# Cross-attention with feed-forward: VectorE's reciprocal, side jobs and TensorE's transposes take other places in the order

## The diff under test

On VectorE the normalisation of the step before is now issued, in every first group, after all jobs but LN and ahead of the LN jobs; before, it stood behind all jobs, and in steps with p = 2 behind `turned` too. The rounding of weights stands behind `turned` instead of ahead of it. Scales of weights 0 and 1 move from groups (12, 1) and (13, 1) to (11, 2) and (12, 2), their rounding from (12, 2) and (13, 2) to (12, 0) and (13, 0), with the load of the weights from (11, 2) to (11, 0). Token statistics 1 and 2 move from (12, 0) and (13, 2) to (12, 1) and (13, 1). In the job lists of the last two steps the output projection WO stands behind the weight transposes WT and the row transposes YT. The work itself is the same.

```diff
@@ phase_jobs
     if n == STEPS - 1:
-        out += [("YT", g, kt) for kt in range(DK)]
+        out = [("YT", g, kt) for kt in range(DK)] + out
...
-    return [("WT", i, j) for i, j in weights.get((n, g), [])] + out if n == STEPS - 1 else \
-        out + [("WT", i, j) for i, j in weights.get((n, g), [])]
+    return [("WT", i, j) for i, j in weights.get((n, g), [])] + out
@@
-W_SCALE = {(12, 1): 0, (13, 1): 1, (14, 1): 2}
-W_ROUND = {(12, 2): 0, (13, 2): 1, (14, 2): 2}
+W_SCALE = {(11, 2): 0, (12, 2): 1, (14, 1): 2}
+W_ROUND = {(12, 0): 0, (13, 0): 1, (14, 2): 2}
 Y_ROWS = {(14, 2): (0, 1), (15, 0): (2,)}
-TOKEN_STATS = {(11, 1): 0, (12, 0): 1, (13, 2): 2}
+TOKEN_STATS = {(11, 1): 0, (12, 1): 1, (13, 1): 2}
@@ sync
-                    if (n, g) == (11, 2):
+                    if (n, g) == (11, 0):
                         wait_ready(sp, ("LN", B - 1, 2, 1))
                         load_fw(0)
                         load_fw(1)
@@ vector
                     jobs = phase_jobs(n, g)
                     for k in jobs:
-                        job(k)
-                    if g == 0 and n and p != 2:
+                        if k[0] != "LN":
+                            job(k)
+                    if g == 0 and n:
                         norm_out(n - 1)
+                    for k in jobs:
+                        if k[0] == "LN":
+                            job(k)
                     if b + 1 < B and (p, g) in STATS_AT and g:
                         stats(b + 1, STATS_AT[p, g])
                     if (n, g) in W_SCALE:
                         block_scales(W_SCALE[n, g])
-                    if (n, g) in W_ROUND:
-                        round_weights(W_ROUND[n, g])
                     for k in jobs:
                         if k[0] == "K" and k[2] < 2:
                             turned(k[1], k[2])
+                    if (n, g) in W_ROUND:
+                        round_weights(W_ROUND[n, g])
                     if (n, g) in TOKEN_STATS:
                         token_stats(TOKEN_STATS[n, g])
-                    if g == 0 and n and p == 2:
-                        norm_out(n - 1)
                     if b + 1 < B and (p, g) in STATS_AT and not g:
                         stats(b + 1, STATS_AT[p, g])
@@ gpsimd
-                    if (n, g) == (14, 0):
+                    if (n, g) == (13, 2):
                         m = QT * (B - 1)
                         wait(pool, ts_done, B - 1)
                         carrier()
```

## The computation

```python
xn, ln = layer_norm(ctx, gamma_x, beta_x), layer_norm(norm(x), gamma_l, beta_l)
q = heads(ln @ Wq) * 64 ** -0.5                # 8 heads of 64
k = concat([rope(heads(xn @ Wk)), heads(ln @ Wk)])   # 1024 + 512 keys
v = concat([heads(xn @ Wv), heads(ln @ Wv)])
x = x + softmax(q @ k.T) @ v @ Wo
# feed-forward on y = norm(x)
def act_qdq(t): s = max(abs(t)) / 32767; return clip(round(t / s)) * s     # one scale for the whole tensor
def lpbq(w): s = max(abs(w in blocks of 32)) / 7; return clip(round(w / s), -8, 7) * s
y = act_qdq(y); up = act_qdq(y @ lpbq(w_up).T); gate = act_qdq(y @ lpbq(w_gate).T)
o = act_qdq(act_qdq(gate * qdq16(sigmoid(gate))) * up)
x = x + o @ lpbq(w_down).T
```

## Baseline

| | |
|---|---|
| median of three runs | 929.11 us (926.85 to 929.6) |
| the profiled execution's own time | 926.25 us |
| its span | 924.3 us |
| TensorE busy (matmul) | 817.0 us, 88% |
| VectorE busy | 676.7 us, 73% |
| GpSimd busy | 590.5 us, 64% |
| ScalarE busy | 482.1 us, 52% |

### Profiler output for the unedited kernel

How to read it: one execution, slowest core, us unless ns; L and a number is a source line. 1 busy time by engine, 2 the same in 40 slices (tenths; PEclk the granted TensorE clock), 3 DMA queues, 4 the chain that set the end, 5 groups by cost and what they waited for, 6 DMA issues and landing times. The chain is left out here.

```text
span 924.3 us, 12924 instructions
## 1 busy us (share of the span) xinstructions
PE 817.0 (88%) x4779; PEld 529.6 (57%) x4779; DVE 676.7 (73%) x783; ACT 482.1 (52%) x688; POOL 590.5 (64%) x349
## 2 busy tenths in 40 slices
PE   7799998999999989999998999999889869962088
PEld 4555655566555555655655565655545558752088
DVE  6855868766777687758757786878877475699975
ACT  5354565635355655544555635354438434798650
POOL 3569877677778676778878586789887600251300
PEclk9899999999999999999999999999999979995589
DMA  8110000001000100010000002000010000000002
GB/s 275 35 58 12 13 12 13 12 12 60 9 25 1 24 0 23 13 58 12 12 12 12 13 12 80 12 12 13 15 43 1 1 1 1 0 1 0 0 25 68
DMA packets 19405, 23.19 MB, mean 25 GB/s; under 512 B 3600, under 2 KB 13968, under 8 KB 19344
## 3 DMA queue, kind: packets, MB, share of 16 engines
q1 hardware_dynamic: 18112, 22.29, 8.3%
q10 hardware_dynamic: 1232, 0.07, 0.1%
HBM read 11.87 MB, written 2.10 MB: 15 GB/s over the span
## 5 line engine op out<-in xcount | busy, mean ns | idle before, releaser
L753 DVE TENSOR_REDUCE mx<-ring 128x2 f32<-128x1024 f32 x192 | 229.2, 1220 | 117.7 <-PE ring L457 117.7
L929 POOL TENSOR_TENSOR acc<-acc,prob 128x1024 f32<-128x1024 f32 x96 | 230.5, 2401 | 34.9 <-ACT prob L577 22.4
L577 ACT ACTIVATE prob<-ring 128x1024 f32<-128x1024 f32 x128 | 127.3, 1023 | 131.9 <-PE ring L478 131.9
L929 POOL TENSOR_TENSOR acc<-acc,xs 128x1024 f32<-128x1024 f32 x47 | 115.1, 2449 | 5.8 <-POOL acc L929 2.5
L478 PE MATMUL ring<-qh,kh 64*128 64x512 f32 x384 | 91.1, 470 | 16.9 <-DVE mx L753 16.6
L577 ACT ACTIVATE xs<-ring 128x1024 f32<-128x1024 f32 x64 | 63.9, 1026 | 62.1 <-PE ring L478 62.1
L478 PEld LDWEIGHTS ring<-qh,kh 64*128 64x128 f32 x384 | 36.1, 184 | 87.3 <-issue 38.1
L457 PE MATMUL ring<-kh,qh 64*128 64x512 f32 x384 | 79.1, 433 | 2.3 <-ACT kh L551 1.2
L478 PE MATMUL ring<-qh,kl 64*128 64x512 f32 x384 | 76.6, 394 | 0.0
L478 PE MATMUL ring<-ql,kh 64*128 64x512 f32 x384 | 76.3, 393 | 0.0
L913 POOL TENSOR_TENSOR kcos<-kcos,rot 128x512 f32<-128x512 f32 x32 | 41.1, 1285 | 52.7 <-DVE kh L745 52.7
(11 more groups left out here) (257 smaller groups left out, 2007.5 us busy)
## 6 DMA issues: line engine op xcount, KB each, us to landing
rot<-early SPq DMA_DIRECT2D x128, 64.0 KB, 2.0
toks<-in_ctx SPq DMA_DIRECT2D x8, 512.0 KB, 5.0
out<-xs SPq DMA_DIRECT2D x8, 256.0 KB, 2.1
xs<-in_x SPq DMA_DIRECT2D x1, 1536.0 KB, 14.8
vals<-in_L_xattn_Wkv SPq DMA_DIRECT2D x2, 512.0 KB, 9.6
toks<-in_L_ffn_w_gate SPq DMA_DIRECT2D x1, 768.0 KB, 5.1
toks<-in_L_ffn_w_up SPq DMA_DIRECT2D x1, 768.0 KB, 7.8
cs<-in_L_ffn_w_down SPq DMA_DIRECT2D x1, 768.0 KB, 4.6
```

The costliest lines, as they stand in the source:

```text
L577: nc.scalar.activation(prob[t % NP], ring[TURN["T", n, kt] % 3][:, :], ACT.Exp).then_inc(exp_done, 1)
L753: dve.tensor_reduce(mx[:, :, qt, c], M[:, :].rearrange("p (h k) -> p h k", h=2), AX.X, ALU.max).then_inc(max_done, 1)
L929: pool.tensor_tensor(acc[:, :], acc[:, :], prob[t % NP], ALU.add).then_inc(add_done, KT - end if kt == end else 1)
```

## On the chip

Faster: a run takes 1.5% less time than it did.

The changed kernel takes 913.69 us (median of four runs, 911.85 to 914.77) against 929.36 us before (four runs, 926.85 to 929.89): a ratio of 0.9846 with a 95% interval of 0.9825 to 0.9866, or 15.7 us less. The profiled execution took 911.85 us, with a span of 910.0 us.

The account below looks back on a forecast made before the run. TensorE was taken to set the attention steps' pace, held up mostly by VectorE's late row maxima. About 10 us from those waits plus 4 to 5 us from steps 13 and 14 made 15 us: 914 us, 906 to 921 (8 in 10).

Parts of the forecast that it names:

- The sum, 15 us: Whole kernel: about 10 us from waits for row maxima plus another 4 to 5 us from steps 13 and 14.
- the 4 to 5 us expected of steps 13 and 14: Steps 13 and 14: TensorE's waits of 2.20 and 1.58 us for maxima go, that of 2.10 us is partly filled.
- the first term: Steps 2, 6, 10: reciprocal fills VectorE's 2.08 us idle time, maxima start some 4 us earlier; about 10 of 11.7 us go.
- the moved side jobs land in groups with some idle time, and I count nothing for them: Groups taking the moved side jobs: some idle time there, so no gain or loss counted.
- the wait of 2.20 us: Steps 13 and 14: TensorE's wait for maxima goes as token statistics and rounding leave the third group of step 13.
- the one of 1.58: Steps 13 and 14: TensorE's 1.58 us wait for maxima goes as the reciprocal no longer waits for the key sum.
- The third reason: Steps 13 and 14: TensorE's 2.10 us wait for the output's low part is partly filled by weight transposes.
- The way to a slower time: Steps 2, 6, 10, 14: later key sum delays TensorE and GpSimd; 1.5 us net loss each gives 935 us; slower chance 0.04.

## Afterwards

### Why the prediction was right, and where a step of it was not

The forecast was 914 us (906 to 921); measured were 913.69. The sum, 15 us, came out at 15.7, but not from the terms as they were put: steps 12 to 14 gave 4.2 us, as the 4 to 5 us expected of steps 13 and 14, only because a loss of 2.4 us and gains of 1.0 and 5.6 us add up to that, which is luck.

**The main cause: VectorE's idle time ahead of the next batch's tiles.** The kernel is faster mainly because in steps 2, 6 and 10 VectorE now does the reciprocal of 3.35 us while it would wait for ScalarE, so that TensorE no longer waits 3.4 us a step for the row maxima: 10.9 us in the three steps. The forecast said that in steps 2, 6 and 10 the reciprocal would fill the 2.08 us in which VectorE waits for ScalarE's tiles, that the maxima would come 4 us earlier, and that about 10 of 11.7 us of TensorE's waits would go. Right: VectorE is free 4.6 us earlier, the waits fell from 11.7 to 1.5 us, and the three steps are 10.9 us shorter, which is most of the gain. With this part alone the kernel took 917.5 us against 927.67, with the same three step lengths to 0.03 us. With the reciprocal ahead of the key sum (`turned`) but still behind the tiles, so that the idle time stayed empty, the three steps gained only 0.5 to 0.7 us each, though the product behind the reciprocal was just as short, 0.69 us. Of the 4.6 us, 2.1 are the filled idle time and 2.5 a product and a tile that are no longer stretched; what the filled time would give with a stretched product is not shown.

**A term that was left out: the clock.** In step 2, after the 3.4 us wait, TensorE's granted clock was 0.50 over a stretch of 2.6 us. Without the wait it stayed at 1.00, and TensorE's busy time in that step is 0.85 us shorter, 2.4 us in the three steps. TensorE's idle time fell by only 8.5 us there, as a new wait of 0.46 us a step came for the output's low part, so the first term, about 10 us, came out at 10.9 with the help of the clock.

**The step that failed: "the moved side jobs land in groups with some idle time, and I count nothing for them".** They cost 2.4 us in step 13 and gave 1.0 us in step 12; alone they showed the same, 2.41 longer and 1.02 shorter. The rounding of one weight takes 2.9 us of VectorE just ahead of the maxima of step 13, where VectorE had 0.91 us of idle time before, and the key sum in front of the rounding waits 1.19 us for GpSimd as well. TensorE then waits 2.23 us for these maxima, where it had no such wait before.

**Step 14: right in direction, for a reason of which half was missing.** The forecast put the wait of 2.20 us down to the side jobs of step 13, the one of 1.58 to the reciprocal behind the key sum, and the one of 2.10 partly to the transposes, 4 to 5 us in all for steps 13 and 14. Step 14 is 5.6 us shorter, and with step 13 longer the two give 3.2 us. But the parts don't add up: alone, the reciprocal's place gave 0.1 us there, the side jobs 3.0, the list order 0.9. The third reason held for its wait and not for the step: with the list order alone the wait of 2.10 us fell to 0.91, but the sum that ends the step waited 2.47 us instead of 0.58 for a weight's low part, and the 0.9 us came from the granted clock, 1.00 instead of 0.93. With the reciprocal's new place alone the waits of 1.58 and 2.10 us nearly vanished and the step stayed as long, because the sum that ends it waited 5.38 us for GpSimd's last addition. GpSimd needed 46.0 us for step 14 before; in the changed kernel, with the two weight products of 2.77 us gone from its queue around that step, it needs 40.4. So taking those two waits away paid nothing while GpSimd's queue was as long as before, and the step became shorter where that queue was shorter; the list order's share beside the two other parts stays open. Of the 5.6 us, 3.5 are idle time of TensorE and 2.1 its busy time, as the granted clock of the step rose from 0.93 to 1.00.

**The way to a slower time did not come about.** It was that the later key sum would make TensorE wait. In step 2 the key sum ends at 147.67 us and TensorE issues the product that needs it at 148.28 us: no wait, with 0.6 us to spare. The product was not stretched: it now runs while GpSimd stands idle for 2.80 us; before, it ran from 150.73 to 153.04 us beside an addition of GpSimd that began at 150.12 us. The Trainium skill, page "SBUF — State Buffer", section "Who interferes with whom", says that a VectorE instruction with two inputs in SBUF contends with a GpSimd instruction that reads SBUF; the traces agree: the same product takes 2.31 us beside GpSimd and 0.69 us without, also in the run with the reciprocal behind the tiles, where GpSimd was idle beside it.

### What to carry to other kernels

Look for the instruction ahead of which an engine idles for another's data, and put work that is already fed into that gap; work placed behind the gap gains almost nothing (0.5 to 0.7 us a step against 3.6). Before counting the removal of a wait as time, look when the other queues end that stage: here GpSimd's additions ended at 46 us of a step of 47, and taking 3.5 us of waits out of it gave 0.1 us as long as they did. A side job that moves is priced at the next handover of its new place: one of 2.9 us where the engine had 0.91 us to spare cost 2.4 us.

### What was not expected of the hardware

TensorE's granted clock fell in one case and not in another after waits of nearly the same length: before, after the 2.20 us wait in step 14, it was 0.76 over the next 7 us; after, with a wait of 2.23 us in step 13, it stayed at 1.00 over the whole step. It differs at the same place too: with the list order alone, which changes nothing in the jobs of that group, the wait in step 14 was 2.21 us and the clock stayed at 1.00 over the next 7 us. So a removed wait may bring its own length or more. The rows (the stretch behind the wait before, the whole of step 13 after, the stretch behind the wait with the list order alone):

```profile
663.00:670.00 7.00, 6.74 (x32) 5.06 (x33) 4.12 (x5) 2.22 (x3) 6.71 (x4) 0.76 0.03 8
```

```profile
600.59:645.11 44.52, 41.08 (x250) 25.02 (x248) 39.18 (x42) 19.20 (x29) 39.21 (x18) 1.00 0.05 13
```

```profile
666.86:673.86 7.00, 6.35 (x38) 4.99 (x40) 4.82 (x5) 2.42 (x4) 6.71 (x4) 1.00 0.08 19
```
